# Masking and adding the attention bias in two column halves

**Profile.** The page is one execution under the profiler, slowest core; times in us unless marked ns, Lnnn a source line. Parts: engine busy times, 40 slices in busy tenths (PEclk is TensorE's granted clock), DMA queues, the critical chain, the costliest instruction groups (busy, mean ns, idle before and its releaser), DMA issues.

```text
span 1906.5 us, 38359 instructions
## 1 busy us (share of the span) xinstructions
PE 1862.5 (98%) x13521; PEld 1324.5 (69%) x13521; DVE 1139.0 (60%) x1846; ACT 743.9 (39%) x758; POOL 131.7 (7%) x80
## 2 busy tenths in 40 slices
PE   7899899999999999999999999999999999997999
PEld 6566586668766786668666776678666876674666
DVE  7999846555554645555554555554554557677444
ACT  5433434343434334343434344343434343334222
POOL 1454300000000000000000000000000001113000
PEclk9999999999999999999999999999999999998999
DMA  6899926985298809983498719881798539862000
GB/s 211 252 290 280 248 58 157 228 191 134 66 231 207 206 0 214 214 193 89 116 225 207 161 33 229 210 194 44 171 214 206 113 80 227 209 145 89 12 11 23
DMA packets 569764, 304.54 MB, mean 160 GB/s; under 512 B 535924, under 2 KB 548230, under 8 KB 551302
## 3 DMA queue, kind: packets, MB, share of 16 engines
q1 hardware_dynamic: 569734, 304.15, 65.6%
HBM read 151.01 MB, written 18.87 MB: 89 GB/s over the span
## 4 chain that ended last, share of the span: by engine, by line
PE 85%; issue 5%; DVE 4%; ACT 1%; DMA 1%; DVEq 0%; SPq 0%; POOL 0%; ACTq 0%; POOLq 0%
PE psum L496 18%; PE psum L498 18%; PE psum L497 18%; PE psum L557 10%; PE psum L562 10%; PE psum L558 10%; DVE logits L886 1%; ACT logits L715 1%; DVE p_lo L902 1%; DVE p_lo L1082 0%; DMA pT_hi<-p_hi 0%; DVE p_hi L1080 0%; DMA bias_tiles<-bias 0%; PE psum L505 0%; DVE q_mem L869 0%
## 5 line engine op out<-in xcount | busy, mean ns | idle before, releaser
L713 ACT ACTIVATE p_hi<-logits,negmax 128x2048 f16<-128x2048 f32 x128 | 256.3, 2002 | 734.5 <-DVE negmax L892 734.5
L557 PE MATMUL psum<-vo,pT_hi 128*128 128x256 f16 x2048 | 455.7, 273 | 3.3 <-DMA pT_hi<-p_hi 2.9
L558 PE MATMUL psum<-vo,pT_hi 128*128 128x256 f16 x2048 | 455.7, 273 | 0.0
L496 PE MATMUL psum<-k_mem,q_mem 128*128 128x512 f16 x1024 | 388.2, 379 | 8.5 <-DVE max_b L886 7.5
L497 PE MATMUL psum<-k_mem,q_mem 128*128 128x512 f16 x1024 | 388.1, 379 | 0.0
L498 PE MATMUL psum<-k_mem,q_mem 128*128 128x512 f16 x1024 | 388.1, 379 | 0.0
L886 DVE CUSTOM_DVE_ANT_0 logits<-psum,bias 128x1024 f32<-128x1024 f32 x128 | 156.7, 1224 | 376.9 <-PE psum L498 368.9
L902 DVE TENSOR_TENSOR p_lo<-logits,p_hi 128x2048 f16<-128x2048 f32 x128 | 336.9, 2632 | 28.9 <-ACT logits L715 27.5
L715 ACT ACTIVATE logits<-logits,negmax 128x2048 f32<-128x2048 f32 x128 | 254.4, 1987 | 0.0
L562 PE MATMUL psum<-vo,pT_lo 128*128 128x256 f16 x2048 | 244.5, 273 | 2.2 <-DMA pT_lo<-p_lo 2.1
L557 PEld LDWEIGHTS psum<-vo,pT_hi 128*128 128x128 f16 x2048 | 200.7, 98 | 42.6 <-issue 9.4
(11 more groups left out here) (114 smaller groups left out, 1864.2 us busy)
## 6 DMA issues: line engine op xcount, KB each, us to landing
bias<-bias_tiles SPq DMA_DIRECT2D x112, 1024.0 KB, 6.2
adj_raw<-in_adj SPq DMA_DIRECT2D x16, 1024.0 KB, 7.7
bias_tiles<-bias SPq DMA_DIRECT2D x16, 1024.0 KB, 5.9
x_raw<-in_x SPq DMA_DIRECT2D x8, 256.0 KB, 3.0
rows<-in_x SPq DMA_DIRECT2D x2, 1024.0 KB, 7.8
pT_hi<-p_hi SPq DMA_TRANSPOSE x128, 6.3
pT_lo<-p_lo SPq DMA_TRANSPOSE x128, 4.3
logits<-in_L_ffn_w SPq DMA_DIRECT2D x8, 256.0 KB, 3.3
```

The lines of the kernel that those rows point to most:

```text
L496: nc.tensor.matmul(o, a_hi, b_hi, start=first, stop=False)
L557: nc.tensor.matmul(o, pT_hi[:, par, t], vo[:, t, 0], start=(t == 0), stop=False)
L558: nc.tensor.matmul(o, pT_hi[:, par, t], vo[:, t, 1], start=False, stop=False)
L713: nc.scalar.activation(p_hi[:, par], logits[:, par], ACT.Exp, bias=negmax[:, par:par + 1], scale=1.0).then_inc(p_hi_ready, 1)
```

**Starting point.**

- median of three runs: 1909.3 us
- profiled execution: own time / span: 1909.06 us / 1906.5 us
- granted clock of TensorE: 0.995 of full speed
- TensorE (PE) busy: 1862.5 us, 98%
- VectorE (DVE) busy: 1139.0 us, 60%
- ScalarE (ACT) busy: 743.9 us, 39%
- GpSimd (POOL) busy: 131.7 us, 7%

**Task.**

```python
q = (x @ Wq).reshape(h, n, d)
k = (x @ Wk).reshape(h, n, d)
v = (x @ Wv).reshape(h, n, d)
a = jnp.einsum('hnd,hmd->hnm', q, k) * scale
a = a + adj + adj
mask = adj == 0.0
a = jnp.where(mask, -1000000.0, a)
a = jax.nn.softmax(a, axis=-1)
a = jnp.where(mask, 0.0, a)
out = jnp.einsum('hnm,hmd->hnd', a, v)
out = out.transpose(1, 0, 2).reshape(n, h * d)
x = x + out @ Wout          # of the normalised x
```

**Modification.** The mask and GpSimd's addition are each made in two halves of the positions' columns. VectorE makes the first half mask of tile i+2 right behind the subtraction of p_lo (or, where none stands there, behind the first biased half) and the second half mask behind the second biased half. GpSimd adds each half when its mask is made. In the first head each biased half waits for its own half of the bias, and the store waits for both.

```diff
+        def position_half(tile, half):
+            return by_position(tile)[:, half * (C // 2):(half + 1) * (C // 2)]
+        def column_half(tile, half):
+            return by_column(tile)[:, half * (C // 2):(half + 1) * (C // 2)]
...
             def store_bias(t, k):
-                sp.wait_ge(bias_made, t + 1)
+                sp.wait_ge(bias_made, 2 * t + 2)
...
                 for k in range(2):
-                    pool.wait_ge(mask_made, 2 * c + k + 1)
-                    nc.gpsimd.tensor_tensor(by_position(bias[:, k]), by_position(bias[:, k]),
-                                            by_column(adj_raw[:, k]), ALU.add).then_inc(bias_made, 1)
+                    for half in range(2):
+                        pool.wait_ge(mask_made, 4 * c + (2 * k + half + 1))
+                        cols = position_half(bias[:, k], half)
+                        nc.gpsimd.tensor_tensor(cols, cols, column_half(adj_raw[:, k], half), ALU.add).then_inc(bias_made, 1)
...
-            def mask(t, par, stored):
-                dve.wait_ge(adj_loaded[par], 8 * (t - par) + 16)
-                if stored:
-                    dve.wait_ge(bias_stored[par], 8 * (t - par))
-                nc.vector.tensor_scalar(by_position(bias[:, par]), by_column(adj_raw[:, par]), 0.0, MASKED,
+            def mask(t, par, half, stored):
+                if half == 0:
+                    dve.wait_ge(adj_loaded[par], 8 * (t - par) + 16)
+                    if stored:
+                        dve.wait_ge(bias_stored[par], 8 * (t - par))
+                        dve.wait_ge(logits_ready, 2 * t + (SCORE_BANKS_FREE - 3))
+                nc.vector.tensor_scalar(position_half(bias[:, par], half), column_half(adj_raw[:, par], half), 0.0, MASKED,
                                         ALU.is_equal, ALU.mult).then_inc(mask_made, 1)
...
-                def bias_row(i, par, between=None):
-                    bias_half(0, par, 2 * ub + 2 * i, bias_there(i, par))
+                def bias_row(i, par, masks, between=None):
+                    bias_half(0, par, 2 * ub + 2 * i, bias_there(i, par, 0))
                     if between:
                         between()
-                    bias_half(1, par, 2 * ub + 2 * i, None)
+                    if masks:
+                        mask(i + 2, par, 0, True)
+                    bias_half(1, par, 2 * ub + 2 * i, bias_there(i, par, 1))
+                    if masks:
+                        mask(i + 2, par, 1, True)
 
                 def step(i, par, masks=False, done=True, normed=True):
-                    bias_row(i, par, lambda: split_probs(1 - par, ub + i - 1))
-                    if masks:
-                        mask(i + 2, par, True)
+                    bias_row(i, par, masks, lambda: split_probs(1 - par, ub + i - 1))
```

More of the change, by code:

```diff
@@ L880, in bias_half @@
                 dve.wait_ge(scores_ready, unit2 + half + 1)
-                if half == 0:
+                if loaded:
                     dve.wait_ge(*loaded)
-                else:
+                if half == 1:
                     dve.wait_ge(logits_ready, unit2 + 1 + SCORE_BANKS_FREE)
@@ L932, in head, with bias_there @@
                 ub = h * NT
-                def bias_there(t, par):
+                def bias_there(t, par, half):
                     if first:
-                        return bias_made, t + 1
-                    return bias_loaded[par], h * (8 * NT) + 8 * t + (16 - 8 * par - 8 * NT)
+                        return bias_made, 2 * t + (half + 1)
+                    return None if half else (bias_loaded[par], h * (8 * NT) + 8 * t + (16 - 8 * par - 8 * NT))
                 def finish(t, par):
@@ L971, in head @@
                             split_proj(h, pair, n)
[L972 to L975, removed]
+                bias_row(0, 0, first)
+                bias_row(1, 1, first)
                 split_probs(0, ub, not first)
-                if first:
-                    mask(3, 1, True)
                 row_scale(0, ub)
-                bias_row(2, 0, lambda: split_probs(1, ub + 1, not first))
-                if first:
-                    mask(4, 0, True)
+                bias_row(2, 0, first, lambda: split_probs(1, ub + 1, not first))
                 row_scale(1, ub + 1)
@@ L1028, in first_masks @@
                         own_wait(dve)
-                    mask(pair - 1, pair - 1, False)
+                    for half in range(2):
+                        mask(pair - 1, pair - 1, half, False)
             head_stats(0)
```

**After the run.** The kernel needs nearly the same time, 0.22% less.

The changed kernel took 1904.53 us (median of 14 runs, 1902.03 to 1907.13), the kernel before 1909.01 us on the same chips (14 runs, 1906.03 to 1910.57): a ratio of 0.9978, 95% interval 0.9971 to 0.9985. It is faster by 4.5 us, about half of the 8.8 us forecast. The profiled executions differ by nearly the same, 4.3 us: spans of 1906.5 and 1902.2 us.

The account below looks back on a forecast made before the run. VectorE, held by GpSimd's addition, was taken to pace the first head: some 12 steps by 0.86 us make 10 us, taken as 8.8 for short adjacency waits, giving 1900.5 us, range 1896.5 to 1906.5.

Parts of the forecast that it names:

- the step of the first head, 11.19 us, to be VectorE's: First head: VectorE, not TensorE, sets the pace; steps 11.15 us apart, about 0.86 us of each not TensorE's.
- The collision: First head: p_lo's subtraction gets nothing done until GpSimd's addition is through; this 3.2 us was to go.
- both halves of the addition over before the next subtraction comes: First head: GpSimd's halves run from 4.9 to 7.7 and 7.7 to 10.5 us; the next subtraction comes at 11.8.
- The second half mask was put at about 1.0 us: VectorE, behind the second biased half: ends near 7.5 us of the step, the second biased half near 6.5.
- TensorE's 10.3 us becomes the step: First head, collision gone: TensorE sets the pace; some 12 steps by 0.86 us make 10 us.
- a short wait: First half mask: its adjacency tile lands at 4.2 us, mask could start at 3.9; gain taken as 8.8 us.
- 0.86: Microseconds of each first-head step that are not TensorE's, to be gained in some 12 steps.
- busy throughout: DMA engines in the first head: the adjacency load takes 7.7 us behind a store, needed about 4 us earlier.
- its way to a slower time: First masks wait some 1.5 us, DMA traffic paces at about 11.4 us a step, 1913 us; slower 0.07.

**Why the direction was right and the size wrong.**

The prediction took the step of the first head, 11.19 us, to be VectorE's, because GpSimd's addition of the whole bias tile held the subtraction of p_lo (5.46 us for 2.29). That was right. With half of each adjacency load left out, the kernel before kept its 11.19 us a step and gained 1.7 us in all, so the DMA traffic didn't pace it.

The collision did give way, but not quite as told. The prediction had both halves of the addition over before the next subtraction comes. In fact the subtraction still takes 2.8 to 3.2 us, since the first half mask starts late and the second addition with it. The second half mask was put at about 1.0 us and takes 2.6, held by the first addition. Neither matters: with the addition cut to a sixteenth both ran free, and a step still took 10.95 us. And the halving alone does it: with both half masks behind the second biased half, the kernel took 1905.06 us, the changed kernel 1904.53.

The Trainium skill, page "SBUF — State Buffer", section "Who interferes with whom", says that VectorE and GpSimd share a port pair as an exclusive lock, and that the second to come blocks until the first is done with its instruction. The traces agree, both ways round: a subtraction of 5.46 us ended 2.15 us after the addition it had met, and with both half masks behind the second biased half, an addition of 2.87 us that met the subtraction took 4.90. So halves help: the subtraction comes in between them.

The step that failed is "TensorE's 10.3 us becomes the step", with a loss of only 1.2 us in all for a short wait. **The main cause of the measured outcome is that the halved addition lets the step fall from VectorE's 11.19 us only to 10.89, where the DMA traffic sets it and VectorE waits 0.6 to 1.2 us a step for its adjacency tile.** With half of each adjacency load left out, and nothing else changed, the same kernel took 10.20 us a step, waited for TensorE, and came to 1891.93 us. So a step gave 0.30 us and not 0.86: ten steps, 3.0 us.

The packets of the 16 DMA engines took 104.1% of the engines' time from 110 to 210 us before and 107.7% after; times the step that is 11.7 us of packets in both. With the addition cut to a sixteenth it was 11.8 us at a step of 10.95, and with both half masks behind the second biased half 11.7 at 10.81. It is no fixed amount: with the loads issued by ScalarE the kernel before had a share of 109.1% at its old step, 12.2 us. The prediction saw the engines "busy throughout" and the load's landing time, and asked whether one tile comes in time; it should have asked how far a step can shrink with the same bytes to move. It had the DMA traffic as the pace only as its way to a slower time, at 11.4 us a step.

A second term was missing: the first steps. The change also put the mask of tile 3 ahead of the first subtraction of p_lo, each half held by an addition. The first p_lo transpose was issued at 81.02 us for 78.49, the next load at 84.20 for 81.64, and the mask that waited for it held the second biased half: tile 2 ended 4.7 us late. With both half masks behind that half, tile 2 ended at 86.00 us for 94.00.

A third was missing on the good side: at the end. The last two tiles, which make no mask, gave 2.5 us, about what the subtraction in the first of them lost: before the change it still met an addition and took 5.37 us, after it 2.89. And the passage to the second head gave another 2.1. Of that, some 1.4 us can be the granted clock, an estimate: from 240 to 250 us it was 0.86 of full speed before (a mean of 2.4 and 1.2 GHz), after TensorE had been busy for only 14.53 of 20 us, and 1.00 after the change, behind 17.80 busy us (10 us by 0.14). At the start the clock went the other way: 0.83 from 60 to 70 us and from 90 to 100 us in the changed kernel, 1.00 in the one before. Late start, steps and end add up: 3.7 - 3.0 - 2.5 - 2.1 = -3.9 us at the second head, of the -4.3 us of the spans. That the late start and the end nearly cancel is luck; neither was forecast. What the clock did to either is argued from the rows, not tried.

What stays open is what in the DMA traffic fixes the value of 10.8 to 10.95 us: full engines, SyncE's queue that issues the transfers, or the round of load, mask, exponential, transposes, store and next load. With both half masks behind the second biased half, the chain that ended last lay in SyncE's queue alone (6.8 to 7.1 us to issue a p_hi transpose, 5.7 in the changed kernel and 4.6 with half loads), and the step was 10.81 us; that speaks against the round. Issuing the load from ScalarE didn't shorten the step in the mean (11.69 us, 1912.42 us in all), but then the mask waited for a store. No run separates full engines from the queue.

**What to carry to other kernels.**

Before you take a wait off the engine that sets the pace, ask what paces the stretch next. Where the DMA share is near 100% (104.1% here), run the kernel with part of the bytes left out: here that showed that the full loads held the step at 10.89 us, and that it would be 10.20 without half of them. Where two engines lock each other out by instructions, halving the longer one can be enough, and its place in the order matters less. And look at the first and last rounds of a loop by themselves: here they moved the time more than ten steady steps.

**What the runs showed of the hardware.**

A mask in f32 with one input in SBUF is held by GpSimd's addition too: 2.59 to 2.62 us for a half that takes 1.09. A mask that had begun first held the addition: 3.65 us for 2.87, with both half masks behind the second biased half. Neither was seen before the change, since the mask then ran while GpSimd was idle.

Moving the 1 MB loads from SyncE to ScalarE gave no DMA time: the share was 108.7% for 107.7 in the changed kernel, and its transposes went from 7.8 and 4.3 to 10.8 and 7.5 us. The Trainium skill, page "DMA: Bandwidth & Descriptors", section "Issuing engines are not separate DMA queues", says that transfers of all issuing engines run on the same 16 DMA engines and interleave. This run agrees.

GpSimd's first two additions, in the stage that splits the weights, delay the first tile by 6.8 us (68.42 us for 61.67 with the addition cut to a sixteenth), in the changed kernel and, by the same end of tile 0 (68.47 us) and a split that takes 5.60 us there, likely in the one before.
